# A vision tower's tail in a new order, the last pair of images first, and without dummy matmuls

## The edit

The lists of all four engines are written anew behind the last slot. VectorE and TensorE take the last pair's context, projection and residual before the logits of the pair ahead of it, and the last pair's logits, weights and slot inputs have functions, tiles and banks of their own, partly on VectorE instead of ScalarE. The hidden units are made in two parts of eight images. The tiles of spread values and of normalised rows are doubled, and token outputs have eight banks instead of three. VectorE copies a part of the transposed probabilities of the last two pairs. The dummy matmuls behind the slots are gone; those at the start stay. In the last turn of the pipeline the routing weights of a pair move behind the next pair's scores. The diff, cut to its core:

```diff
-EARLY_IMAGES = B - 4
+EARLY_IMAGES = B // 2
...
-        hid_ps = s_ps[:, 0, :]
+        hid_bank = [s_ps[:, 0, :], q_ps]
         ys_bank = [s_ps[:, 1, :], s_ps[:, 2, :], s_ps[:, 1, :], s_ps[:, 2, :]]
-        y_bank = [t_ps, k_ps, q_ps]
+        y_bank = [o_ps, s_ps[:, 0, :], s_ps[:, 1, :], s_ps[:, 2, :], t_ps, k_ps, w_ps, q_ps]
         yc_ps = o_ps
+        def logits_bank(p):
+            return o_ps if p == PAIRS - 2 else q_ps
...
-            for first, end in ((0, 3), (3, PAIRS - 2), (PAIRS - 1, PAIRS)):
+            for first, end in ((0, 4), (4, PAIRS - 2), (PAIRS - 1, PAIRS)):
...
+            def last_slot_logits():
+                pe.wait_ge(xnt_ready, PAIRS)
+                pe.wait_ge(dexp_ready, PAIRS - 2)
+                mm(q_ps[0:64, 0:129], ident_b[:, 0:64], slot_mask[:, :], start=True, stop=False)
+                two_chunks(q_ps[0:64, 0:129], lambda k: slot_dirs[:, k, :, :].rearrange("p b s -> p (b s)"),
+                           lambda k: xn_t[:, k, :], first=False).then_inc(slot_logits_done, 1)
+            def last_token_logits():
+                two_chunks(t_ps[:, 0:NS], lambda k: xn_t[:, k, 0:128], lambda k: slot_dirs[:, k, 0, :])\
+                    .then_inc(token_logits_done, 1)
+            def turn_last_disp():
+                pe.wait_ge(last_disp_ready, 1)
+                pe.wait_ge(h1_ready, PAIRS)
+                tr(k_ps[:, 0:128], last_disp[:, :], ident[:, :]).then_inc(disp_turned, 1)
+            def turn_last_comb():
+                pe.wait_ge(comb_ready, PAIRS)
+                pe.wait_ge(cexp_ready, PAIRS)
+                tr(t_ps[:, 0:128], comb[:, :, :, :].rearrange("p c b s -> p (c b s)"), ident[:, :]).then_inc(comb_turned, 1)
...
+            def last_slot_inputs():
+                pe.wait_ge(last_dispt_ready, 1)
+                pe.wait_ge(xrel_ready, PAIRS)
+                for kc in range(KC):
+                    last = mm(k_ps[0:DC, kc * 64:(kc + 1) * 64], xn_rel[(PAIRS - 1) % 2][:, kc * DC:(kc + 1) * DC],
+                              last_disp_t[:, :], start=True, stop=True)
+                last.then_inc(last_inputs_done, 1)
...
             queries_and_keys(PAIRS - 1)
-            turn_weights(PAIRS - 4)
             turn_probs(PAIRS - 2)
             values(PAIRS - 1)
             masks(PAIRS - 1)
             scores(PAIRS - 1)
             turn_norm2(PAIRS - 3, t_ps)
             context(PAIRS - 2, o_ps)
-            slot_inputs(PAIRS - 4)
+            turn_weights(PAIRS - 4)
             logits_by_token(PAIRS - 3)
             logits_by_slot(PAIRS - 3)
-            keep_clock(WAIT_SOFTMAX, t_ps)
+            slot_inputs(PAIRS - 4)
             turn_context(PAIRS - 2, o_ps)
             turn_probs(PAIRS - 1)
             projection(PAIRS - 2, o_ps)
             context(PAIRS - 1, k_ps)
+            hidden_units(range(0, EARLY_IMAGES))
+            turn_context(PAIRS - 1, k_ps)
+            projection(PAIRS - 1, k_ps)
             turn_weights(PAIRS - 3)
-            turn_context(PAIRS - 1, k_ps)
             turn_norm2(PAIRS - 2, t_ps)
             slot_inputs(PAIRS - 3)
-            projection(PAIRS - 1, k_ps)
             logits_by_token(PAIRS - 2)
             logits_by_slot(PAIRS - 2)
-            pe.wait_ge(slots_ready, EARLY_IMAGES // 2)
-            hidden_units(range(0, EARLY_IMAGES))
-            keep_clock(WAIT_NORM2, o_ps)
+            slot_outputs(0)
+            turn_norm2(PAIRS - 1, t_ps)
+            slot_outputs(1)
+            last_slot_logits()
+            last_token_logits()
             turn_weights(PAIRS - 2)
-            keep_clock(WAIT_NORM2, o_ps)
-            turn_norm2(PAIRS - 1, t_ps)
-            keep_clock(WAIT_COPY, o_ps)
-            logits_by_token(PAIRS - 1)
-            logits_by_slot(PAIRS - 1)
+            turn_last_disp()
+            token_outputs(0)
+            token_outputs(1)
+            last_slot_inputs()
+            token_outputs(2)
+            token_outputs(3)
             slot_inputs(PAIRS - 2)
-            slot_outputs(0)
-            slot_outputs(1)
-            keep_clock(WAIT_COPY, o_ps)
-            turn_weights(PAIRS - 1)
+            cls_outputs(0)
+            turn_last_comb()
+            pe.wait_ge(last_slots_ready, 1)
+            pe.wait_ge(slots_ready, PAIRS - 1)
+            hidden_units(range(EARLY_IMAGES, B))
+            cls_outputs(1)
             slot_outputs(2)
-            token_outputs(0)
-            slot_inputs(PAIRS - 1)
-            token_outputs(1)
-            pe.wait_ge(slots_ready, PAIRS)
-            hidden_units(range(EARLY_IMAGES, B))
-            for p in range(2, EARLY_IMAGES // 2):
+            slot_outputs(3)
+            for p in range(4, 6):
                 token_outputs(p)
-            keep_clock(WAIT_COPY, o_ps)
-            slot_outputs(GROUPS - 1)
-            for c in range(GROUPS - 1):
-                cls_outputs(c)
-            token_outputs(PAIRS - 2)
-            token_outputs(PAIRS - 1)
-            cls_outputs(GROUPS - 1)
+            for p in range(6, PAIRS):
+                token_outputs(p)
+            cls_outputs(2)
+            cls_outputs(3)
...
+                spread_values(t + 1)
                 normalise_context(t, o_ps)
-                spread_values(t + 1)
                 if t == 1:
                     cls_weights()
-                routing_weights(t - 1)
+                if t < PAIRS - 3:
+                    routing_weights(t - 1)
+                else:
+                    largest_scores(t + 1)
...
+            def turned_late_probs(p):
+                dve.wait_ge(pt_done, 2 * p + 2)
+                dve.wait_ge(pv_done, p)
+                dve.tensor_copy(probs_t[:, 2:HP, :].rearrange("p i q -> p (i q)"), s_ps[:, 1, 0:4 * 128])\
+                   .then_inc(late_pt_ready, 1)
...
+            def last_slot_weights():
+                dve.wait_ge(last_dexp_ready, 1)
+                dve.reciprocal(last_d_inv[:, :], last_d_sum[:, :]).then_inc(last_dinv_ready, 1)
+                dve.wait_ge(last_dinv_ready, 1)
+                dve.tensor_scalar(last_disp[0:64, :], last_d_exp[:, 0:128], last_d_inv[:, 0:1], None, ALU.mult)\
+                   .then_inc(last_disp_ready, 1)
+            def last_token_weights():
+                dve.wait_ge(cexp_ready, PAIRS)
+                dve.reciprocal(c_inv[:, :], c_sum[:, :]).then_inc(cinv_ready, 1)
+                dve.wait_ge(cinv_ready, PAIRS)
+                dve.wait_ge(dc_done, PAIRS - 1)
+                dve.scalar_tensor_tensor(comb[:, (PAIRS - 1) % 2], c_exp[:, :].unsqueeze(1).to_broadcast([128, 2, NS]),
+                                         c_inv[:, 0:1], block_mask[:, :, :], ALU.mult, ALU.mult).then_inc(comb_ready, 1)
+            def turned_last_disp():
+                dve.wait_ge(disp_turned, 1)
+                dve.tensor_copy(last_disp_t[:, :], k_ps[:, 0:64]).then_inc(last_dispt_ready, 1)
...
+            def slot_inputs(p):
+                dve.wait_ge(last_inputs_done, 1)
+                for kc in range(KC):
+                    last = dve.tensor_scalar(slots_t[:, kc, 2 * p:2 * p + 2, :].rearrange("d b s -> d (b s)"),
+                                             k_ps[0:DC, kc * 64:(kc + 1) * 64], cls_xn_t[:, kc, 0:1], None, ALU.add)
+                last.then_inc(last_slots_ready, 1)
...
-            largest_scores(PAIRS - 2)
             subtract_largest(PAIRS - 2, 0)
             subtract_largest(PAIRS - 2, 1)
             residual_and_mean(PAIRS - 3, o_ps)
             variance(PAIRS - 3)
+            routing_weights(PAIRS - 4)
+            turned_late_probs(PAIRS - 2)
             norm2(PAIRS - 3)
             largest_scores(PAIRS - 1)
             subtract_largest(PAIRS - 1, 0)
             subtract_largest(PAIRS - 1, 1)
             normalise_context(PAIRS - 2, o_ps)
             spread_values(PAIRS - 1)
+            turned_late_probs(PAIRS - 1)
             largest_logits(PAIRS - 3)
+            residual_and_mean(PAIRS - 2, o_ps)
+            normalise_context(PAIRS - 1, k_ps)
+            variance(PAIRS - 2)
             routing_weights(PAIRS - 3)
-            residual_and_mean(PAIRS - 2, o_ps)
-            variance(PAIRS - 2)
-            normalise_context(PAIRS - 1, k_ps)
             norm2(PAIRS - 2)
-            largest_logits(PAIRS - 2)
             residual_and_mean(PAIRS - 1, k_ps)
             variance(PAIRS - 1)
-            routing_weights(PAIRS - 2)
-            norm2(PAIRS - 1)
             dve.wait_ge(const_a, EXPERT_MASK)
             spread_hidden(range(0, EARLY_IMAGES))
-            dve.wait_ge(xnt_done, PAIRS)
-            dve.wait_ge(ll_done, PAIRS - 1)
-            dve.tensor_copy(xn_t[:, :, 0:128], t_ps[0:DC, 0:256].rearrange("p (k r) -> p k r", k=KC)).then_inc(xnt_ready, 1)
-            largest_logits(PAIRS - 1)
+            norm2(PAIRS - 1)
+            largest_logits(PAIRS - 2)
             slot_biases(0)
-            routing_weights(PAIRS - 1)
             slot_biases(1)
-            slot_biases(2)
-            for p in range(2):
```

(94 more changed lines are left out.)

67 lines of the change are left out of this document (41 added, 26 removed).

## What the kernel has to compute

```python
h = einsum('bnd,de->bne', patches(x), W) + b          # 16 images, 64 patches of 768, width 192
h = concatenate([cls_tok, h], axis=1)                  # 65 tokens
h = h + attn(layernorm(h))                             # 12 heads of 16, causal
X = l2_normalize(layernorm(h)); sp = l2_normalize(slot_params) * scale
logits = einsum('bmd,dnp->bmnp', X, sp)                # 8 experts x 4 slots
D = softmax(logits, over the tokens m); C = softmax(logits, over the 32 slots)
X_tilde = einsum('bmd,bmnp->bnpd', X, D)               # slot inputs
H = gelu(X_tilde @ W_down + b_down)                    # hidden units of the experts, 24 each
Y = einsum('bnpd,bmnp->bmd', H @ W_up + b_up, C)       # slot outputs, then token outputs
return h + Y
```

## Where the time went without the edit

| | before |
|---|---|
| median of 3 runs | 119.72 us (118.33 to 121.35) |
| the profiled execution's own time | 118.9 us |
| its span in the profile | 117.1 us |
| granted TensorE clock, mean over the span | 0.971 of full |
| TensorE matmul busy | 106.9 us (91%) |
| VectorE busy | 73.7 us (63%) |
| ScalarE busy | 52.2 us (45%) |
| GpSimd busy | 28.0 us (24%) |

### Its profile

The page is one execution under the profiler, slowest core; times in us unless marked ns, Lnnn a source line. Parts: engine busy times, 40 slices in busy tenths (PEclk is TensorE's granted clock), DMA queues, the critical chain, the costliest instruction groups (busy, mean ns, idle before and its releaser), DMA issues.

```text
span 117.1 us, 3237 instructions
## 1 busy us (share of the span) xinstructions
PE 106.9 (91%) x1222; PEld 91.7 (78%) x1222; DVE 73.7 (63%) x269; ACT 52.2 (45%) x165; POOL 28.0 (24%) x65
## 2 busy tenths in 40 slices
PE   6977989998999899999999999999999399899891
PEld 4667778986997899899899989988688187786550
DVE  5305628689856974985697498579393807553512
ACT  2200541732654266357348437555456237774000
POOL 5702481055241043023204302400400222200000
PEclk9999999999999999999999999999999986999679
DMA  3998400040040004003100400000000000000222
GB/s 84 363 286 282 145 0 6 0 134 8 0 128 12 0 3 134 6 0 82 58 0 6 140 0 0 0 6 0 3 6 0 0 0 6 3 0 0 101 101 71
DMA packets 2751, 6.36 MB, mean 54 GB/s; under 512 B 320, under 2 KB 1104, under 8 KB 2736
## 3 DMA queue, kind: packets, MB, share of 16 engines
q1 hardware_dynamic: 2160, 5.47, 15.0%
q10 hardware_dynamic: 576, 0.69, 1.8%
HBM read 5.36 MB, written 0.80 MB: 53 GB/s over the span
## 4 chain that ended last, share of the span: by engine, by line
PE 56%; issue 18%; DVE 10%; DMA 7%; POOL 4%; ACT 2%; ACTq 1%; DVEq 0%; POOLq 0%
PE t_ps L449 10%; PE q_ps L374 10%; DMA pa<-pack_a 7%; PE k_ps L374 5%; PE o_ps L374 4%; PE k_ps L462 3%; PE s_ps L598 3%; PE s_ps L497 3%; PE o_ps L509 2%; PE o_ps L369 2%; PE s_ps L486 2%; POOL ln_s L323 2%; PE w_ps L374 2%; PE w_ps L556 2%; PE s_ps L473 1%
## 5 line engine op out<-in xcount | busy, mean ns | idle before, releaser
L323 POOL TENSOR_TENSOR ln_s<-ln_s,powers 128x2 f32<-128x2 f32 x8 | 5.7, 707 | 41.7 <-DVE ln_s L752 41.7
L449 PE MATMUL t_ps<-wt,xt_next 128*128 128x192 f32 x72 | 12.7, 326 | 0.0
L449 PEld LDWEIGHTS t_ps<-wt,xt_next 128*128 128x128 f32 x72 | 11.5, 190 | 0.0
L1078 ACT ACTIVATE probs<-s_sub 128x260 f32<-128x260 f32 (+1 forms) x16 | 8.3, 525 | 2.6 <-DVE s_sub L832 2.3
L323 POOL TENSOR_TENSOR ln_rstd<-ln_rstd,powers 128x1 f32<-128x1 f32 x8 | 4.4, 552 | 18.0 <-DVE ln_rstd L862 18.0
L1060 ACT ACTIVATE q_t<-q_ps 96x256 f32<-96x256 f32 x8 | 3.0, 380 | 12.7 <-PE q_ps L374 12.7
L832 DVE TENSOR_TENSOR s_sub<-s_ps,s_max 128x260 f32<-128x260 f32 (+1 forms) x16 | 8.6, 553 | 0.1
L826 DVE TENSOR_REDUCE s_max<-s_ps 128x12 f32<-128x780 f32 x8 | 7.8, 970 | 1.4 <-PE s_ps L486 1.3
L374 PE MATMUL q_ps<-ln_t,pb 96*96 96x128 f32 (+1 forms) x64 | 8.5, 274 | 0.0
L374 PE MATMUL k_ps<-ln_t,pb 96*96 96x128 f32 (+1 forms) x64 | 8.3, 271 | 0.0
L856 DVE TENSOR_TENSOR h_all<-t_ps,pa 128x192 f32<-128x192 f32 x7 | 2.5, 358 | 8.8 <-DMA pa<-pack_a 5.7
(11 more groups left out here) (199 smaller groups left out, 245.7 us busy)
## 6 DMA issues: line engine op xcount, KB each, us to landing
xt_next<-xt SPq DMA_DIRECT2D x7, 384.0 KB, 3.1
pc<-pack_c SPq DMA_DIRECT2D x1, 769.0 KB, 10.3
wt<-wtok SPq DMA_DIRECT2D x2, 288.0 KB, 4.0
out_tok<-h_all SPq DMA_DIRECT2D x2, 288.0 KB, 2.1
pb<-pack_b SPq DMA_DIRECT2D x1, 432.0 KB, 9.1
xt_first<-xt ACTq DMA_DIRECT2D x2, 192.0 KB, 4.3
pa<-pack_a ACTq DMA_DIRECT2D x1, 194.5 KB, 8.0
pd<-pack_d SPq DMA_DIRECT2D x1, 192.0 KB, 8.9
```

The costliest lines, as they stand in the source:

```text
L323: pool.tensor_tensor(dst, src, exponents, ALU.pow).then_inc(step, 1)
L449: last = mm(bank[:, 0:D], x[:, c, :], wt[:, c, :], start=c == 0, stop=c == PC - 1)
L1078: act.activation(probs[:, r].rearrange("p r m j -> p (r m j)"), s_sub[:, r].rearrange("p r h j -> p (r h j)"), ACT.Exp, scale=SM_SCALE)\
```

## Measured

Change in run time: -6.7%.

The changed kernel took 111.59 us in the median (110.79 to 117.83), the kernel before 119.03 us beside it: a ratio of 0.9333, 95% interval 0.9205 to 0.946, 6.7% faster. The same kernel measured once more gave 0.925 (0.9194 to 0.9306). The forecast was 116.8 us. The granted TensorE clock differs between executions of the changed kernel: of twelve, six are at 0.998 to 1.0 and take 109.85 to 111.12 us, two at 0.985 and 0.969 take 112.06 and 113.23 us, four at 0.912 or 0.913 take 117.8 to 119.0 us, and the ratios leave the slowed ones out.

A forecast was written before the change was run, and what follows sets the result against it. The prediction took the last pair's serial walk from attention to experts, queued behind the pair before it, to set the end, though TensorE looks full: 119.7 - 3.0 - 1.4 + 0.9 + 0.6 = 116.8 us, range 114.0 to 119.6.

The forecast's parts named there:

- The last pair ahead of the pair before it: Tail: last pair's context, projection and residual ahead of second-last pair's logits; 1.8 us from VectorE's wait, about 1.2 from earlier context.
- Dummies on the chain: Tail: eight dummy matmuls on the chain, four at 104.46 and four at 110.19, go for 1.4 us; other 28 give nothing.
- The charge of 0.9 us for more work behind the hidden units: Last hidden units: eight images instead of four, two slot-output groups and four token outputs behind, slot inputs gating; 0.9 us lost.
- The gate that the forecast named: Last hidden units: second-last pair's slot inputs, on ScalarE behind a table load, now gate them; within the 0.9 us charge.
- The clock: TensorE's clock in the tail: without dummies one more dip after waits, about 0.6 us lost on the chain.
- The way to a slower kernel that the forecast named: Clock lower from about 96 us to the end, 4 to 5 us of chain matmuls doubled, near 121 us; slower by over 2%: 0.11.

## Looking back

### Why the forecast had the direction and missed the size

**The main cause of the gain is the order of the tail.** The kernel went from 119.03 to 111.59 us (ratio 0.9333, interval 0.9205 to 0.946), where the forecast was 116.8 us. Measured from the first pair's scores to the start of the last VectorE addition, the kernel before needs 95.65 us in its profile, the changed one 87.85, and the same in two more profiles at full clock (87.85 and 87.86). Holding the old kernel at full clock, with no dummies on its chain, gives 93.23. So of 7.80 us, 5.38 are the new order, with the tiles and banks that came with it, and 2.42 the dummies and the low clock together. Alone, no run took the eight banks of the token outputs, the two halves of the hidden units, or VectorE's copies of the probabilities. Taking the dummies out of the old order alone gave 1.0009 (0.9942 to 1.0077): there the clock fell to half from 95 to 108 us, the stretch ahead of the last hidden units grew by 2.21 us, and that ate the 1.91 freed behind them.

**The last pair ahead of the pair before it: right.** The forecast counted 3.0 us, 1.8 for VectorE's wait for the older pair's logits and 1.2 for an earlier context. The profiles show 1.26 us up to the context and 2.30 us from there to the normalised rows, 3.56 together, of which 0.51 came back in the old order too when its clock was held: 3.05 us for the order. Putting the older pair's logits first again moved the last pair's normalised rows back by 2.75 us and brought VectorE's wait back as 2.62 us.

**Dummies on the chain: right in part.** Eight were counted at 1.4 us. Taking all eight from the old order at full clock left the stretch with the first four at 7.87 us, so those four had filled a wait for VectorE; only the later four lay in the way, with 0.97 us.

**The charge of 0.9 us for more work behind the hidden units: wrong in sign.** This is the step that failed most. The forecast saw that eight images instead of four pass the last hidden units, that a table load of ScalarE gates them, and that two groups of slot outputs and four token outputs come behind them, "where before one group and two pairs remained". That count of the old list is wrong: behind its last hidden units stood one group, the token outputs of six pairs and all four parts of the cls outputs. In the changed list it is two groups, four pairs and three parts, because the outputs of two more pairs and one part moved into waits ahead of that point. So this stretch took 5.22 us, against 5.59 in the old order at full clock, although its slot outputs rose from 0.85 to 1.54 us. With the token outputs of the first four pairs and two parts of the cls outputs put back behind, more than the old order had there, the stretch took 8.76 us, in part at half clock, and the kernel 113.27 us instead of 110.0.

The stretch up to the hidden units became 1.17 us shorter. The early outputs don't do this: with them put back it was shorter still, 6.45 instead of 6.70 us. What got shorter is the last pair's own path. From the start of its normalised rows to the end of its slot inputs it took 7.82 us in the kernel before:

```profile
106.98 0.51 ACT L1120 ACTIVATE slots_t<-w_ps,cls_xn_t 96x64 f32<-96x64 f32 x2 [0.81 <-PE w_ps L556]
```

and 5.51 in the changed one, where the second-last pair's slot inputs follow them at 6.55:

```profile
99.44 0.47 DVE L1044 TENSOR_SCALAR slots_t<-k_ps,cls_xn_t 96x64 f32<-96x64 f32 x2
100.44 0.51 ACT L1234 ACTIVATE slots_t<-w_ps,cls_xn_t 96x64 f32<-96x64 f32 x2
```

The gate that the forecast named is thus there, but it takes back only a part of what that path saves, and TensorE's own list reaches the hidden units no earlier: adding the second-last pair's slot inputs on VectorE, past the table load, changed nothing (ratio 0.9318, 0.926 to 0.9376, against 0.9313 without). Which step of the last pair's path saves the 2.3 us is open; its copies put back on ScalarE made no difference that can be told (0.9337 against 0.9313). In all, 1.54 us were gained here instead of 0.9 lost.

**The clock: wrong in sign in half of the executions.** The forecast added a dip, 0.6 us, because the dummies go. Six of twelve executions of the changed kernel have none, with a mean clock of 0.998 to 1.0, where the kernel before fell to 0.50 at 95 and at 109 us and none of 23 executions was above 0.971. At full clock this is some 1.45 us gained, an estimate from the old order held at full clock: 0.51 ahead of the last pair's normalised rows, and 0.94 in three steps behind the hidden units that took 3.43 us and then 2.49. The old tail leaves TensorE idle longer ahead of its first fall. Busy time by stretch of the kernel before:

```profile
90.00:91.00 1.00, 0.85 (x25) 0.73 (x24) 0.62 (x4) 0.51 (x4) 0.00 (x0) 1.00 0.00 0
91.00:92.00 1.00, 0.41 (x2) 0.20 (x2) 0.91 (x4) 0.33 (x2) 0.00 (x0) 1.00 0.00 0
92.00:93.00 1.00, 0.00 (x0) 0.00 (x0) 0.89 (x4) 0.16 (x1) 0.69 (x1) 1.00 0.00 0
93.00:94.00 1.00, 0.51 (x3) 0.26 (x4) 0.76 (x3) 0.38 (x1) 0.06 (x2) 1.00 0.00 0
```

and of the changed kernel:

```profile
90.00:91.00 1.00, 0.47 (x3) 0.22 (x3) 0.77 (x7) 0.99 (x5) 0.70 (x1) 1.00 0.00 0
91.00:92.00 1.00, 1.00 (x7) 0.98 (x8) 0.79 (x4) 0.25 (x2) 0.00 (x0) 1.00 0.00 0
```

TensorE is busy for 1.77 of the 4 us there, and in the changed kernel for 3.03 (0.47, 1.00 and 1.56 in its stretches). 19 dummies in those gaps and eight around the last hidden units held the old kernel at 1.0 in all eleven executions, at a ratio of 0.9878 (0.9834 to 0.9922). The forecast took dummies for what holds the clock; with the work closer together it was held more often without them. That the closer work is the reason is argued from these rows, not shown by a run of its own. The Trainium skill, TensorE: Matmul & The Clock Gate, "What's actually happening", says that the lower setting is the default and activity releases it. The old kernel's rise at 99 us, with TensorE busy throughout from 94 us on, agrees; the changed kernel's execution at 0.912 doesn't, since it stayed at 0.50 from 94 to 106 us with TensorE busy for 11.99 of the 12 us, and there the measurement decides.

**What the forecast left out**: 0.76 us ahead of the last pair's scores and 0.27 us at the output, which it put at nothing. The doubled values tile, the obvious candidate for the first, is worth 0.15 us there (65.13 against 64.98 us), and alone in the old kernel it gave 0.9995 (0.995 to 1.004). The rest is the changed order of the last slot, which wasn't tried alone. Another 0.95 us of the profiles' difference lies ahead of all reordered work, at the landing of the first constants, and whether the change has a part in it is open. So the forecast's 3.0 + 1.4 - 0.9 - 0.6 = 2.9 us stand against 3.05 + 0.97 + 1.54 + 1.45, with 0.76, 0.27 and 0.95 beside them: the 9.0 us between the two profiles.

**The way to a slower kernel that the forecast named does occur in part**: it had the lower level from about 96 us to the end eat the whole gain, near 121 us. Four of twelve executions had a mean clock of 0.912 or 0.913 and took 117.8 to 119.0 us; in the one profiled the clock fell at 91 us and stayed down for about 20 us. Nine dummies in the two gaps ahead of that point gave 110.01 and 110.19 us in two measurements, 12 of 12 executions at 0.998 or more, with no cost at full clock. In the median of all executions that version beats the changed kernel (111.59 and 112.03 us); among executions at full clock the two are alike, with ratios to the kernel before of 0.9313 (0.9269 to 0.9356) and 0.9333 (0.9205 to 0.946).

### What to carry to other kernels

In a tail where each engine works its list in order, ask which item's chain ends last and put its steps first on every engine; then fill the waits of that chain with finished work of other items, which shortens the end, and here went with a steadier TensorE clock. Before charging for work behind a step, count in both lists what stands there. Judge dummies by a run without them at a known clock: in one order they were worth nothing, in the other 36 of them cost some 2.6 us, and nine in two gaps gave a steady time. Read the granted clock of every execution ahead of comparing times, and cut both profiles at the same instructions before naming a cause.

### What the runs showed of the hardware

The clock can fall behind short waits and stay down under full work. In the changed kernel's execution at 0.912, by stretch:

```profile
90.00:92.00 2.00, 1.19 (x5) 0.94 (x6) 1.70 (x9) 1.52 (x5) 0.70 (x1) 0.86 0.00 0
92.00:94.00 2.00, 1.77 (x9) 1.26 (x7) 1.21 (x6) 0.78 (x3) 0.00 (x0) 0.50 0.00 0
94.00:96.00 2.00, 2.00 (x12) 1.94 (x12) 1.14 (x5) 1.97 (x5) 1.57 (x3) 0.50 0.03 8
```

Ahead of the fall TensorE's waits for the context were 0.61 and 0.47 us; from 94 to 106 us the engine is busy for 11.99 of 12 us and yet stays at 0.50, the lower of its two levels (1.2 of 2.4 GHz), until about 112 us. The instruction lists of such executions and of those at 1.0 are the same, and so is what TensorE did: cut at the same instructions, it was busy for 2.91 of the four us up to 91.28 us in this execution, and for 2.91 of the four us up to 91.00 us in the one at 0.998, which kept its clock. A second surprise: in the kernel before with its last slot outputs moved ahead of the token outputs, the last 12 KB of output took 3.1 us to land instead of 1.5, behind larger outputs issued shortly ahead of them.
